# Attention on one core: K and Q kept in both halves of the partitions, products of scores with 64 rows

## The chip, the cores and the metric

The kernel runs on one core of a Trainium2 chip. The metric is the device time of one execution in microseconds (us), lower is better; for a kernel the median of its runs is given.

## What is computed

The program is one decoder layer: a gated delta rule with its projections and convolution, then cross attention of 1024 query rows (4 x 256 tokens) over 6404 keys (4 x 1601), then a feed-forward part with a 2:4 choice. The change lies in the cross attention, which has 16 heads of 16 numbers each:

```python
q = _fq_sym(q, axis=-1)
k = _fq_sym(k, axis=-1)
v = _fq_sym(v, axis=2)
attn = jnp.einsum('bhqd,bhkd->bhqk', q, k)
attn = jax.nn.softmax(attn.astype(jnp.float32), axis=-1)
attn = _fq_unsigned(attn, axis=-1)
out = jnp.einsum('bhqk,bhkd->bhqd', attn, v)
```

Here `_fq_sym` rounds to 8-bit steps with a sign, and `_fq_unsigned` rounds the weights of a row to 255 steps of its maximum.

## The kernel before

The phases of the layer follow each other; each is written engine by engine, and semaphores set the order between the engines. `phase_attention` comes after the phases that make keys, values and queries. Keys lie in DRAM (`k_dram`), 48 rows for each head: a key is held as three bfloat16 parts of 16 numbers, so a product of scores sums over KR = 48 rows. `Q3T`, `Vq` and `sq_all` lie in SBUF and hold queries (48 rows), values and the scales of the queries for all heads.

The work is cut into units. A unit is one tile of 128 queries of one head; there are 16 heads of 8 tiles, 128 units. The instructions of a pair of heads (UNITS = 16 units) are written out, the first and the last pair by themselves and the six pairs between in a loop (`each_pair`). For each head SP loads `K` (48 x 6404), `Q` (48 x 1024), `V` and `a_sq` into one of two sets of buffers; `load` issues these DMAs. The first two heads are loaded at the start, each later head while the one before it is worked on (`reload`). Rows 48 to 127 of K and Q are cleared once and stay zero, so that a product can use all 128 rows of the array.

The scores of a unit are computed twice. `find` (L1851) makes 512 keys at a time in a ring of three banks `a_ps`, and VectorE takes their maximum (L1954); after 13 groups `make_bias` turns the 13 maxima into the bias of the exponential. One unit later `score` (L1861) makes the same scores again, 1024 keys at a time by two products into one of two `e_ps`, and ScalarE takes the exponential from there and writes the rounded weights as 16-bit numbers into `prob` (L1929). SP issues a DMA that transposes `prob` in three pieces of 16 chunks into `pT` (L1821); TensorE turns the last three chunks itself (`turn_rest`, L1887). `weigh` (L1877) multiplies the chunks of `pT` by `V`: 16, 16 and 19 products of 16 columns, the last of the 19 over 4 keys only.

TensorE's order within a unit is fixed in `step`: for each group of 1024 keys first `score`, then the first `find` of a later group, then perhaps a `weigh`, then the second `find`. SP's queue holds loads and transposes in one order. When a head has been used up, its buffers are loaded again behind the transposes that stand ahead of the load in that order.

Of the kernel before, what the change touches and what calls it, by code (L numbers as in the profile page):

```python
# [17 lines left out]
P = 128  # L18
# [1249 lines left out]
KR = PARTS * HD  # L1268
# [423 lines left out]
BANK = 512  # L1692
GA = BANK
GE = 2 * BANK
AGROUPS = (KEYS + GA - 1) // GA
GROUPS = (KEYS + GE - 1) // GE
PER_T = GE // P
# [12 lines left out]
def phase_attention(nc, sem, consts, Q3T, sq_all, Vq, k_dram, att):  # L1710
# [4 lines left out]
    with ExitStack() as ctx:  # L1715
# [42 lines left out]
        def ga(k):  # L1758
            return slice(k * GA, min((k + 1) * GA, KEYS))
# [13 lines left out]
        def at(j, per_unit, i, k):  # L1773


            return j * (UNITS * per_unit) + per_unit * i + k
# [31 lines left out]
        @block.sync  # L1808
        def _(sp):
            def load(hh, par):  # L1810
                sp.dma_start(K[par][0:KR], k_heads[:, bass.ds(hh, 1), :].rearrange("r a k -> r (a k)")).then_inc(head_in[par], 16)
                sp.dma_start(Q[par][0:KR], Q3T[:, bass.ds(hh, 1), :].rearrange("r a k -> r (a k)")).then_inc(head_in[par], 16)
                sp.dma_start(V[par][:], Vq[:, bass.ds(hh, 1)].rearrange("p a c d -> p (a c) d")).then_inc(head_in[par], 16)
                sp.dma_start(sq[par][:], sq_all[:, bass.ds(hh, 1), :].rearrange("p a t -> p (a t)")).then_inc(head_in[par], 16)

            def turn(j, i, p):

                c0, c1 = piece_chunks(p)
                sp.wait_ge(e_read, at(j, GROUPS, i, PIECES[p][1]))
                reach(sp, pv_done, at(j, len(PIECES), i - 2, p + 1))  # L1820
                sp.dma_start_transpose(pT[parity(i)][:, c0:c1, :],  # L1821
                                       prob[parity(i)][:, c0 * P:c1 * P]).then_inc(turned[parity(i)][p], 16)

            def reload(j, hh, par):

                sp.wait_ge(pv_done, at(j, len(PIECES), NT * (par + 1), 0))
                load(hh, par)

            for i in range(2):
                sp.wait_ge(zeros_ready, i + 1)  # L1830
                load(i, i)
            sp.wait_ge(const_ready, 1)
            for j in range(NH // 2):
                for i in range(UNITS):
                    for p in range(len(PIECES)):
                        turn(j, i, p)
                    if i == 0 and j > 0:
                        reload(j - 1, 2 * j + 1, 1)
                    if i == NT and j < NH // 2 - 1:
                        reload(j, 2 * j + 2, 0)  # L1840

        @block.tensor
        def _(pe):
            def find(j, i, k):

                hp, t = head(i)
                if t == 0 and k == 0:
                    pe.wait_ge(head_in[hp], 64 * (j + 1 + i // UNITS))
                first = i % UNITS == 0 and k == 0
                reach(pe, a_read, at(j, AGROUPS, i, k if first else k - ARING + 1))  # L1850
                nc.tensor.matmul(a_ps[(i % UNITS + k) % ARING][:, 0:ga(k).stop - ga(k).start], Q[hp][:, t * P:(t + 1) * P],  # L1851
                                 K[hp][:, ga(k)], start=True, stop=True).then_inc(a_full, 1)

            def score(j, i, k):

                hp, t = head(i)
                reach(pe, e_read, at(j, GROUPS, i, k - 1))
                lo, hi = ge(k).start, ge(k).stop
                for s in range(lo, hi, BANK):
                    e = min(s + BANK, hi)  # L1860
                    last = nc.tensor.matmul(e_ps[(i + k) % 2][:, s - lo:e - lo], Q[hp][:, t * P:(t + 1) * P],  # L1861
                                            K[hp][:, s:e], start=True, stop=True)
                last.then_inc(e_full, 1)

            def weigh(j, i, p):

                hp, t = head(i)
                pe.wait_ge(turned[parity(i)][p], 16 * (same_parity(j, i) + 1))
                c0, c1 = piece_chunks(p)
                if p == 0:  # L1870
                    reach(pe, att_done, at(j, 1, i, 0))
                    pe.wait_ge(rest_read, at(j, 1, i, 1))
                if p == len(PIECES) - 1:
                    c1 = CH
                for c in range(c0, c1):
                    keys = min(P, KEYS - c * P)
                    last = nc.tensor.matmul(o_ps[:, 0:HD], pT[parity(i)][0:keys, c, :].bitcast(F16),  # L1877
                                            V[hp][0:keys, c, :], start=(c == 0), stop=(c == CH - 1))
                last.then_inc(pv_done, 1)

            def turn_rest(j, i):

                pe.wait_ge(e_read, at(j, GROUPS, i, GROUPS))
                reach(pe, att_done, at(j, 1, i, 0))
                for c in range(REST0, CH):
                    keys = min(P, KEYS - c * P)
                    last = nc.tensor.transpose(rest_ps[0:keys, c - REST0, :],  # L1887
                                               prob[parity(i)][:, c * P:c * P + keys].bitcast(BF16), identb[:])
                last.then_inc(rest_full, 1)

            pe.wait_ge(const_ready, 1)
            for k in range(AGROUPS):
                find(0, 0, k)
            for k in range(FIND_AHEAD):
                for a in a_groups(k):
                    find(0, 1, a)

            def step(j, s, i, k, more):
                if i < UNITS:
                    score(j, i, k)  # L1900
                turned_rest = lagging(j, s, REST_LAG)
                if turned_rest and turned_rest[1] == GROUPS - 1:
                    turn_rest(j, turned_rest[0])
                unit, group = found(s, more)
                if unit is not None:
                    find(j, unit, a_groups(group)[0])
                weighed = lagging(j, s, WEIGH_LAG)
                if weighed and piece_ending(weighed[1]) is not None:
                    weigh(j, weighed[0], piece_ending(weighed[1]))
                if unit is not None:  # L1910
                    for a in a_groups(group)[1:]:
                        find(j, unit, a)
            each_pair(pe, step, WEIGH_LAG)

        @block.scalar
        def _(act):
            act.wait_ge(const_ready, 1)

            def exponentials(j, i, k):

                hp, t = head(i)
                if k == 0:
                    act.wait_ge(bias_ready, at(j, 1, i, 1))
                    reach(act, sum_ready, at(j, 1, i - 1, 0))
                for p, (first, _) in enumerate(PIECES):
                    if k == first:
                        reach(act, turned[parity(i)][p], 16 * same_parity(j, i))
                act.wait_ge(e_full, at(j, GROUPS, i, k + 1))
                nc.scalar.activation(prob[parity(i)][:, ge(k)], e_ps[(i + k) % 2][:, 0:ge(k).stop - ge(k).start],  # L1929
                                     ACT.Exp, bias=bias[parity(i)][:, 0:1], scale=sq[hp][:, t:t + 1],  # L1930
                                     accum_out=sums[parity(i)][:, k:k + 1]).then_inc(e_read, 1)

            def keep_rest(j, i):

                act.wait_ge(rest_full, at(j, 1, i, 1))
                reach(act, pv_done, at(j, len(PIECES), i - 1, 0))
                whole, keys = KEYS // P - REST0, KEYS % P
                nc.scalar.copy(pT[parity(i)][:, REST0:REST0 + whole, :].bitcast(I32), rest_ps[:, 0:whole, :].bitcast(I32))
                nc.scalar.copy(pT[parity(i)][0:keys, CH - 1, :].bitcast(I32),
                               rest_ps[0:keys, whole, :].bitcast(I32)).then_inc(rest_read, 1)  # L1940

            def step(j, s, i, k, more):
                if i < UNITS:
                    exponentials(j, i, k)
                turned_rest = lagging(j, s, KEEP_LAG)
                if turned_rest and turned_rest[1] == GROUPS - 1:
                    keep_rest(j, turned_rest[0])
            each_pair(act, step, KEEP_LAG)

        @block.vector  # L1950
        def _(dve):
# [5 lines left out]
            def make_bias(j, i):  # L1957

                hp, t = head(i)
                if t == 0:  # L1960
                    dve.wait_ge(head_in[hp], 64 * (j + 1 + i // UNITS))
                dve.wait_ge(a_read, at(j, AGROUPS, i, AGROUPS))
                nc.vector.tensor_reduce(nmax[parity(i)][:], gmax[parity(i)][:], AX_X, ALU.max,
                                        negate=True).then_inc(max_ready, 1)
# [383 lines left out]
```

## Time and profile before

| | |
|---|---|
| median of 3 runs | 2904.11 us (2903.82 to 2907.34) |
| profiled execution | 2916.45 us |
| its span | 2914.7 us |
| TensorE busy (products) | 2529.9 us, 87% |
| VectorE busy | 2253.8 us, 77% |
| ScalarE busy | 1899.2 us, 65% |
| granted TensorE clock, mean | 0.952 |

Busy times are shares of the whole span, over phases with different limits; a busy TensorE counts a product from its start to its modelled end, and products overlap. The granted clock is a share of 2.4 GHz.

### The profile page before, as it was taken

What the parts mean: (1) busy time and instruction counts of PE and PEld (TensorE: products, weight loads), DVE (VectorE), ACT (ScalarE), POOL (GpSimd) and SP (SyncE); (2) the same over time, 40 slices, a digit from 0 to 9 for tenths busy, and PEclk for the clock granted to TensorE, in tenths of its full rate; (3) what the DMA queues carried; (4) which work ended last, traced back from release to release, by engine and by line L of the source; (5) the groups of instructions that cost most, each with busy time, mean ns of one, the idle gap of its engine ahead of it and who ended that gap; (6) DMA issues with size and microseconds to landing.
All of it is one profiled execution on the core that took longest, in us unless ns stands there. A gap on an engine that the chain in (4) does not pass through costs nothing. (4 is left out here: it accounts for less than half of the span.)

```text
span 2914.7 us, 63654 instructions
## 1 busy us (share of the span) xinstructions
PE 2529.9 (87%) x21550; PEld 1698.4 (58%) x21550; DVE 2253.8 (77%) x4558; ACT 1899.2 (65%) x4303; POOL 639.2 (22%) x963
## 2 busy tenths in 40 slices
PE   4899999999999999997883789989898989899777
PEld 3677777787777777786442344444444444444444
DVE  4577776666666776774996899989898989899756
ACT  3555545565555545552562699989898989899822
POOL 1444444433334444430660000000000000000000
PEclk7999999999999999998996899999999999999889
DMA  2000011010010011101330799999999999999810
GB/s 49 15 21 23 22 23 23 20 23 20 12 23 21 22 23 23 23 9 33 95 100 17 145 198 190 194 193 194 181 195 178 197 182 198 183 200 200 176 46 13
DMA packets 931984, 269.67 MB, mean 93 GB/s; under 512 B 885300, under 2 KB 924984, under 8 KB 930872
## 3 DMA queue, kind: packets, MB, share of 16 engines
q1 hardware_dynamic: 931640, 265.20, 46.2%
q8 instruction: 202, 3.31, 0.5%
q14 instruction: 142, 1.16, 0.1%
HBM read 43.72 MB, written 15.08 MB: 20 GB/s over the span
## 5 line engine op out<-in xcount | busy, mean ns | idle before, releaser
L1954 DVE TENSOR_REDUCE gmax<-a_ps 128x1 f32<-128x512 f32 (+1 forms) x1664 | 1003.4, 662 | 82.6 <-PE a_ps L1851 81.0
L1929 ACT ACTIVATE prob<-e_ps,bias,a_sq 128x1024 int16<-128x1024 f32 (+1 forms) x896 | 982.2, 1097 | 95.4 <-PE e_ps L1861 94.3
L1851 PE MATMUL a_ps<-K,Q 128*128 128x512 bf16 (+1 forms) x1664 | 571.7, 382 | 18.3 <-DMA a_sq<-sq_all 14.8
L1861 PE MATMUL e_ps<-K,Q 128*128 128x512 bf16 (+1 forms) x1664 | 510.3, 383 | 83.0 <-ACT prob L1929 46.5
L929 DVE SCALAR_TENSOR_TENSOR conv<-raw,cw,conv 128x1024 f32<-128x1024 f32 x192 | 255.7, 1333 | 94.2 <-ACT conv L755 92.3
L1861 PEld LDWEIGHTS e_ps<-K,Q 128*128 128x128 bf16 x1664 | 136.6, 98 | 289.6 <-ACT prob L1929 201.7
L1877 PEld LDWEIGHTS o_ps<-V,pT 128*128 128x128 f16 (+1 forms) x6528 | 228.4, 96 | 127.0 <-issue 44.7
L1877 PE MATMUL o_ps<-V,pT 128*128 128x16 bf16 (+1 forms) x6528 | 233.0, 170 | 40.4 <-DMA pT<-prob 39.8
L447 PE MATMUL pj<-xnT,wk 128*128 128x512 f32 x512 | 247.1, 624 | 23.1 <-issue 12.1
L1851 PEld LDWEIGHTS a_ps<-K,Q 128*128 128x128 bf16 x1664 | 153.6, 98 | 170.9 <-DVE gmax L1954 46.1
L754 ACT COPY raw<-pj 128x512 f32<-128x512 f32 x128 | 74.8, 584 | 247.2 <-PE pj L447 247.2
L1233 POOL TENSOR_TENSOR R<-T,last_e 128x512 f32<-128x512 f32 x32 | 32.6, 1039 | 671.4 <-DVE T L991 671.4
L447 PEld LDWEIGHTS pj<-xnT,wk 128*128 128x128 f32 x512 | 97.1, 198 | 123.3 <-issue 105.6
L1929 ACT ACTIVATION_READ_ACCUMULATOR prob<-e_ps,bias,a_sq 128x1 f32 x896 | 167.7, 187 | 0.0
L458 PE MATMUL pj<-wk,xnT 128*128 128x256 f32 x512 | 125.3, 388 | 0.0
L1225 POOL TENSOR_TENSOR lane_w<-lane_w,lane_t 128x15 f32<-128x15 f32 (+7 forms) x240 | 104.1, 434 | 38.1 <-DVE T L991 20.5
L1218 POOL TENSOR_TENSOR lane_t<-lane_w,lane_n 128x15 f32<-128x15 f32 (+7 forms) x240 | 100.8, 420 | 36.7 <-DMA lane_n<-lane_n_dram 17.8
L1053 DVE SCALAR_TENSOR_TENSOR x_sb<-ob,rr,x_sb 128x256 f32<-128x256 f32 x256 | 106.0, 475 | 2.9 <-PE ob L610 2.8
L765 ACT ACTIVATE sz<-pj 128x512 f32<-128x512 f32 x64 | 38.0, 593 | 103.6 <-PE pj L458 103.6
L458 PEld LDWEIGHTS pj<-wk,xnT 128*128 128x128 f32 x512 | 92.9, 191 | 11.9
L967 DVE TENSOR_SCALAR X<-bank 128x128 f32<-128x128 f32 x64 | 18.7, 292 | 98.9 <-PE bank L518 98.9
L1534 PE MATMUL kv_ps<-wkv,cxT 128*128 128x512 f32 (+1 forms) x204 | 93.5, 601 | 0.4 <-DVE Vf L1624 0.4
(251 smaller groups left out, 4592.4 us busy)
## 6 DMA issues: line engine op xcount, KB each, us to landing
wk<-in_L_attn_W_qkvz SPq DMA_DIRECT2D x16, 768.0 KB, 4.4
K<-k_parts SPq DMA_DIRECT2D x16, 600.4 KB, 6.9
k_parts<-k3T SPq DMA_DIRECT2D x25, 384.0 KB, 4.3
cx<-in_ctx SPq DMA_DIRECT2D x25, 256.0 KB, 4.2
pT<-prob SPq DMA_TRANSPOSE x384, 4.0
wo<-in_L_attn_W_out SPq DMA_DIRECT2D x16, 256.0 KB, 2.9
lane_n_dram<-NT SPq DMA_DIRECT2D x256, 8.0 KB, 1.5
V<-Vq SPq DMA_DIRECT2D x16, 204.0 KB, 7.4
```

What stands on the lines that cost most here:

```text
L447: last = nc.tensor.matmul(ps[:], wk[par][:, k, col:col + P], xnT[:, k, hf * 512:(hf + 1) * 512], start=(k == 0), stop=(k == KD - 1))
L458: last = nc.tensor.matmul(ps[:, b * HV * P:(b + 1) * HV * P], xnT[:, k, toks(c, b0 + b)], wk[par][:, k, 2 * P + HV * P:WCOLS], start=(k == ...
L929: nc.vector.scalar_tensor_tensor(conv[tile][:], raw[tile % 2][:, :, tap:tap + S], cw[par][:, tile, tap:tap + 1], conv[tile][:], ALU.mult, ...
L1053: last = nc.vector.scalar_tensor_tensor(rows, ob[b // 2][:, b % 2, :], rr[g][:, b:b + 1], rows, ALU.mult, ALU.add)
L1218: nc.gpsimd.tensor_tensor(product, lane_w[:, 0:r, j:j + 1].broadcast_to([P, r, t]), lane_n[:, j:j + 1, r:SUB].broadcast_to([P, r, t]), ALU ...
L1225: last = nc.gpsimd.tensor_tensor(lane_w[:, 0:r, r:SUB], lane_w[:, 0:r, r:SUB], product, ALU.subtract)
L1534: last = nc.tensor.matmul(kv_ps[c][0:rows, :], cxT[i % 2][c][:, kk, 0:rows], wkv[:, kk, :], start=(kk == 0), stop=(kk == KD - 1))
L1851: nc.tensor.matmul(a_ps[(i % UNITS + k) % ARING][:, 0:ga(k).stop - ga(k).start], Q[hp][:, t * P:(t + 1) * P], K[hp][:, ga(k)], start=True, ...
L1861: last = nc.tensor.matmul(e_ps[(i + k) % 2][:, s - lo:e - lo], Q[hp][:, t * P:(t + 1) * P], K[hp][:, s:e], start=True, stop=True)
L1877: last = nc.tensor.matmul(o_ps[:, 0:HD], pT[parity(i)][0:keys, c, :].bitcast(F16), V[hp][0:keys, c, :], start=(c == 0), stop=(c == CH - 1))
L1929: nc.scalar.activation(prob[parity(i)][:, ge(k)], e_ps[(i + k) % 2][:, 0:ge(k).stop - ge(k).start], ACT.Exp, bias=bias[parity(i)][:, 0:1], ...
L1954: nc.vector.tensor_reduce(gmax[parity(i)][:, k:k + 1], a_ps[(i % UNITS + k) % ARING][:, 0:ga(k).stop - ga(k).start], AX_X, ALU.max).then_i ...
```

## The change

K and Q are loaded twice, into rows 0 to 47 and into rows 64 to 111 (`COPIES`). A product of scores uses 64 rows of the array instead of 128: `find` takes the upper half for even groups of 512 keys and the lower for odd ones, `score` the same by the group of 512 keys (`TILES`). The zero rows beside the 48 stay. `e_full` now counts each product of `score` and not each 1024 keys, and ScalarE's wait counts so too. The products with V and the transposes on TensorE keep 128 rows. Nothing changes in the order of TensorE, VectorE and ScalarE.

```diff
+TILES = (slice(0, P // 2), slice(P // 2, P))
+COPIES = (slice(0, KR), slice(P // 2, P // 2 + KR))
+HEAD_IN = 16 * (2 * len(COPIES) + 2)
...
-                sp.dma_start(K[par][0:KR], k_heads[:, bass.ds(hh, 1), :].rearrange("r a k -> r (a k)")).then_inc(head_in[par], 16)
-                sp.dma_start(Q[par][0:KR], Q3T[:, bass.ds(hh, 1), :].rearrange("r a k -> r (a k)")).then_inc(head_in[par], 16)
+                for rows in COPIES:
+                    sp.dma_start(K[par][rows], k_heads[:, bass.ds(hh, 1), :].rearrange("r a k -> r (a k)")).then_inc(head_in[par], 16)
+                    sp.dma_start(Q[par][rows], Q3T[:, bass.ds(hh, 1), :].rearrange("r a k -> r (a k)")).then_inc(head_in[par], 16)
                 sp.dma_start(V[par][:], Vq[:, bass.ds(hh, 1)].rearrange("p a c d -> p (a c) d")).then_inc(head_in[par], 16)
...
-                nc.tensor.matmul(a_ps[(i % UNITS + k) % ARING][:, 0:ga(k).stop - ga(k).start], Q[hp][:, t * P:(t + 1) * P],
-                                 K[hp][:, ga(k)], start=True, stop=True).then_inc(a_full, 1)
+                rows = TILES[k % 2]
+                nc.tensor.matmul(a_ps[(i % UNITS + k) % ARING][:, 0:ga(k).stop - ga(k).start], Q[hp][rows, t * P:(t + 1) * P],
+                                 K[hp][rows, ga(k)], start=True, stop=True).then_inc(a_full, 1)
...
-                    last = nc.tensor.matmul(e_ps[(i + k) % 2][:, s - lo:e - lo], Q[hp][:, t * P:(t + 1) * P],
-                                            K[hp][:, s:e], start=True, stop=True)
-                last.then_inc(e_full, 1)
+                    rows = TILES[s // BANK % 2]
+                    nc.tensor.matmul(e_ps[(i + k) % 2][:, s - lo:e - lo], Q[hp][rows, t * P:(t + 1) * P],
+                                     K[hp][rows, s:e], start=True, stop=True).then_inc(e_full, 1)
...
-                act.wait_ge(e_full, at(j, GROUPS, i, k + 1))
+                act.wait_ge(e_full, at(j, AGROUPS, i, min(2 * k + 2, AGROUPS)))
```

The place in the program's order that moves is SP's queue at each reload. Before, one reload stands between two runs of 24 transposes (those of eight units):

```order
L1821 DMA_TRANSPOSE pT<-prob 128x16x128 x24
L1811 DMA K<-k_parts 48x6404
L1812 DMA Q<-Q3T 48x1024
L1813 DMA V<-Vq 128x816
L1814 DMA a_sq<-sq_all 128x8
L1821 DMA_TRANSPOSE pT<-prob 128x16x128 x24
```

In the changed kernel the same place reads (its lines stand four further down):

```order
L1825 DMA_TRANSPOSE pT<-prob 128x16x128 x24
L1815 DMA K<-k_parts 48x6404
L1816 DMA Q<-Q3T 48x1024
L1815 DMA K<-k_parts 48x6404
L1816 DMA Q<-Q3T 48x1024
L1817 DMA V<-Vq 128x816
L1818 DMA a_sq<-sq_all 128x8
L1825 DMA_TRANSPOSE pT<-prob 128x16x128 x24
```

Two more DMAs, a K and a Q, now stand ahead of the 24 transposes that follow the reload. The end of a unit on TensorE, with the numbers of the buffers, reads in both kernels as here in the one before (a find of the next unit, the 19 products with V, the second find, the next unit's first scores):

```order
L1861 MATMUL e_ps0<-K0,Q0 128x260
L65 REGISTER_ALU
L1851 MATMUL a_ps2<-K0,Q0 128x512
L1877 MATMUL o_ps<-V1,pT1 128x16 x19
L65 REGISTER_ALU
L1851 MATMUL a_ps0<-K0,Q0 128x512
L65 REGISTER_ALU
L1861 MATMUL e_ps1<-K0,Q0 128x512 x2
```

Nothing moved there. In the changed kernel the short product and the first find use the upper 64 rows, the 19 use 128 (the last of them 4), the second find uses the lower 64, and the two scores use the upper and the lower.

## Rows read from the trace of the kernel before

**Rows 1.** The page: span; busy time (share) and instructions of each engine.

```profile
span 2914.7 us, 63654 instructions
...
PE 2529.9 (87%) x21550; PEld 1698.4 (58%) x21550; DVE 2253.8 (77%) x4558; ACT 1899.2 (65%) x4303; POOL 639.2 (22%) x963
```

**Rows 2.** By stretch: length; PE, PEld, DVE, ACT, POOL busy; clock, DMA share, GB/s.

```profile
1607.00:1616.00 9.00, 0.00 (x0) 0.00 (x0) 3.86 (x7) 0.00 (x0) 0.00 (x0) 0.50 0.91 149
1616.00:2761.00 1145.00, 1016.94 (x10240) 524.98 (x10240) 1044.29 (x2175) 1031.85 (x2049) 0.00 (x0) 0.97 1.00 190
```

**Rows 3.** An undisturbed stretch of the attention stage, same columns.

```profile
2226.00:2274.00 48.00, 44.92 (x460) 23.60 (x459) 47.54 (x99) 46.91 (x95) 0.00 (x0) 1.00 0.96 190
```

**Rows 4.** VectorE's timeline: start, us, engine, line, operation, count.

```profile
2237.26 4.01 DVE L1954 TENSOR_REDUCE gmax<-a_ps 128x1 f32<-128x512 f32 x7
...
2241.50 0.22 DVE L1966 SCALAR_TENSOR_TENSOR bias<-nmax,a_sq,ln 128x1 f32<-128x1 f32 x1
2241.64 1.35 DVE L1954 TENSOR_REDUCE gmax<-a_ps 128x1 f32<-128x512 f32 x2
...
2242.99 1.28 DVE L1954 TENSOR_REDUCE gmax<-a_ps 128x1 f32<-128x512 f32 x2
```

**Rows 5.** Waits from 1720 to 2760 us: who for whom, total, times, longest.

```profile
DVE gmax L1954 <- PE a_ps L1851: 72.1, 56, 6.6
...
PE o_ps L1877 <- DMA pT<-prob: 34.3, 14, 4.0
PE e_ps L1861 <- issue: 20.8, 5, 5.9
```

**Rows 6.** SP's queue at one reload: start, us, DMA issued.

```profile
2207.34 0.57 SPq L1811 DMA_DIRECT2D K<-k_parts  x1
...
2209.94 12.79 SPq L1821 DMA_TRANSPOSE pT<-prob  x4
```

**Rows 7.** TensorE's first weights with V behind two reloads.

```profile
2219.48 0.56 PE L1877 MATMUL o_ps<-V,pT 128*128 128x16 bf16 x16 [4.00 <-DMA pT<-prob]
...
2287.66 0.48 PE L1877 MATMUL o_ps<-V,pT 128*128 128x16 bf16 x13 [1.66 <-DMA pT<-prob]
```

**Rows 8.** The reloads' DMAs: count, KB each, median us to landing.

```profile
K<-k_parts SPq DMA_DIRECT2D x14, 600.4 KB, 6.9
...
Q<-Q3T SPq DMA_DIRECT2D x14, 96.0 KB, 7.2
```

**Rows 9.** K's first load alone, a reload, transposes alone.

```profile
1608.40:1611.40 3.00, 0.00 (x0) 0.00 (x0) 2.76 (x3) 0.00 (x0) 0.00 (x0) 0.50 1.13 192
2208.90:2215.40 6.50, 6.04 (x60) 3.19 (x59) 6.43 (x15) 6.33 (x14) 0.00 (x0) 1.00 1.08 145
2227.00:2228.50 1.50, 1.50 (x11) 0.71 (x10) 1.50 (x4) 1.50 (x5) 0.00 (x0) 1.00 1.27 289
```

**Rows 10.** TensorE, sixteen products with V and the next start.

```profile
2236.65 0.55 PE L1877 MATMUL o_ps<-V,pT 128*128 128x16 bf16 x16
2237.06 0.38 PE L1851 MATMUL a_ps<-K,Q 128*128 128x512 bf16 x1
```

**Rows 11.** TensorE at the end of a unit, nineteen products with V.

```profile
2240.89 0.28 PE L1861 MATMUL e_ps<-K,Q 128*128 128x260 bf16 x1 [0.38 <-ACT prob L1929]
...
2241.23 0.71 PE L1877 MATMUL o_ps<-V,pT 128*128 128x16 bf16 x19
2241.87 0.39 PE L1851 MATMUL a_ps<-K,Q 128*128 128x512 bf16 x1
2242.10 0.59 PE L1861 MATMUL e_ps<-K,Q 128*128 128x512 bf16 x2
```

**Rows 12.** ScalarE over the same place.

```profile
2242.73 1.21 ACT L1929 ACTIVATE prob<-e_ps,bias,a_sq 128x1024 int16<-128x1024 f32 x1 [0.17 <-PE e_ps L1861]
```

**Rows 13.** Behind a stall, and a stretch behind the stage with little work.

```profile
2221.00:2223.00 2.00, 2.00 (x11) 0.80 (x10) 1.29 (x2) 1.59 (x3) 0.00 (x0) 0.50 1.20 270
2773.00:2784.00 11.00, 6.64 (x35) 5.27 (x33) 6.30 (x23) 4.50 (x12) 0.00 (x0) 0.97 0.21 67
```

More of the change, by code:

```diff
@@ L1847, in find @@
                 if t == 0 and k == 0:
-                    pe.wait_ge(head_in[hp], 64 * (j + 1 + i // UNITS))
+                    pe.wait_ge(head_in[hp], HEAD_IN * (j + 1 + i // UNITS))
                 first = i % UNITS == 0 and k == 0
                 reach(pe, a_read, at(j, AGROUPS, i, k if first else k - ARING + 1))
-                nc.tensor.matmul(a_ps[(i % UNITS + k) % ARING][:, 0:ga(k).stop - ga(k).start], Q[hp][:, t * P:(t + 1) * P],
-                                 K[hp][:, ga(k)], start=True, stop=True).then_inc(a_full, 1)
+                rows = TILES[k % 2]
+                nc.tensor.matmul(a_ps[(i % UNITS + k) % ARING][:, 0:ga(k).stop - ga(k).start], Q[hp][rows, t * P:(t + 1) * P],
+                                 K[hp][rows, ga(k)], start=True, stop=True).then_inc(a_full, 1)
             def score(j, i, k):
@@ L1960, in make_bias @@
                 if t == 0:
-                    dve.wait_ge(head_in[hp], 64 * (j + 1 + i // UNITS))
+                    dve.wait_ge(head_in[hp], HEAD_IN * (j + 1 + i // UNITS))
                 dve.wait_ge(a_read, at(j, AGROUPS, i, AGROUPS))
```

## Prediction

> **What bounds the kernel now.** I read the page first: a span of 2914.7 us in which TensorE is busy 87% and VectorE 77% [rows 1]. That average mixes stages, so I cut the span at the attention stage, the only one that the change touches: it starts to compute at 1616 us and ends at 2761 us, 1145 us in which TensorE is busy for 1017, VectorE for 1044 and ScalarE for 1032 [rows 2]. All three look nearly full, so the question is which one the others wait for.
>
> In an undisturbed stretch of 48 us VectorE is busy for 47.54 us, ScalarE for 46.91 and TensorE for 44.92 [rows 3]. VectorE runs 99 instructions there, 17 for each unit (a unit is one 128-query tile of one head: 13 group maxima and 4 small ones), so a unit takes 48 / (99/17) = 8.24 us. One unit on VectorE in order of time shows why: the maxima follow each other without a gap, seven in 4.01 us, and the bias and the next unit follow at once [rows 4]. The one soft place is the pair at 2241.64: two maxima in 1.35 us, where the next two take 1.28, so VectorE loses about 0.07 us per unit to TensorE. In the 48 us it is idle for 0.46 us in 5.8 units, 0.08 us per unit. If TensorE were infinitely fast, 128 units could give back 128 x 0.08 = 10 us. That is the ceiling of what faster products of scores bring in steady work.
>
> The rest of the stage is stalls: 1145 - 128 x 8.24 = 90 us. The waits from 1720 to 2760 us say what they are [rows 5]: TensorE waited 34.3 us, in 14 waits, for the transposed weights pT that a DMA brings, 20.8 us, in 5 waits, for nothing that the profile shows (at the boundaries of the loop, which the change doesn't touch), and VectorE 72.1 us for TensorE; the 72.1 - 34.3 - 20.8 = 17 us that are left are slow restarts. The DMA waits belong to the reloads of K, Q, V and a_sq, once per head. At the one at 2207.34, SP issues four loads, and then four DMA transposes take it 12.79 us, about 3.2 each [rows 6]; in steady work three are issued per 8.24 us unit. They queue behind the load, so at 2219.48 TensorE has stood for 4.00 us; the mildest reload that I found, at 2287.66, still cost 1.66 us [rows 7]. So every reload uses up all its slack already, and what is added to it is added to the time.
>
> **The change, part by part.**
>
> *The copies.* Every load now issues K and Q twice. There are 14 reloads in the stage, and the second copies carry 600.4 + 96.0 KB, 713 thousand bytes, each time [rows 8]. How long does that occupy the queue? The trace has three rates [rows 9]. The first load of K alone, with nothing else in flight, moves 192 GB/s: 713 / 192 = 3.7 us. A whole load inside the stage moves 145: 4.9 us. The transposes reach 289, the best rate in the stage: 2.5 us. I take 4.2 us, between the first two, which are rates of loads in rows of this size. Since no slack is left, 14 x 4.2 = 58.8 us (bounds 14 x 2.5 = 35 and 14 x 4.9 = 69).
>
> The Trainium skill ("DMA: Bandwidth & Descriptors", Specifications) gives a limit of about 358 GB/s for HBM on one core and 435 for the fabric. By these the copies would take an estimated 615/358 + 98/435 = 1.9 us, some 29 us over the stage and its start. This trace's loads reach about half of that limit, 192, and the measurement decides.
>
> *The start.* TensorE does nothing from 1607 to 1616 us, while the first heads are loaded [rows 2]. The first product waits for all of head 0, whose load grows by the same bytes, at the rate of the first load 3.7 us (2.5 to 4.9). I add 3.8.
>
> *Two more issues on SP per load*, 0.6 us each [rows 6], lie under the load, which the transposes behind them wait for anyway: nothing; without that cover, 14 x 1.2 = 17 us.
>
> *The products.* Their number, columns and order stay. What changes is that a product now uses 64 rows, alternately of the upper and the lower half. No row here shows two half-array products side by side, so I bound it. At best two run at once and a pair costs the array 0.22 us, about the pitch of one (two take 0.59 from the first start, one 0.39), instead of twice that; at worst nothing overlaps [rows 11]. Against that stands a cost of switching between products of 128 rows and smaller ones. The trace shows one: the last of the 19 products of weights with V has 4 rows. Sixteen such products take 0.41 us to the next start, 19 take 0.64 [rows 10, 11]. Three more at 0.41/16 would be 0.08, so going in and out of the smaller size costs 0.16 us, 0.08 per switch. Per unit the new kernel enters and leaves 128 rows four times (three groups of weights, one of transposes); two of the leavings exist already, so six switches are new: 0.5 us of TensorE per unit.
>
> The Trainium skill ("TensorEngine Tiling (Array Packing)", Key Properties) says that changing the tiling mode drains TensorE, which speaks against this change. The row of 0.16 us agrees that there is such a cost and gives its size.
>
> What reaches the end of the unit? TensorE holds about 7.2 us of work per 8.24 us unit (26 products of scores at 0.22 at most, and 0.41 + 0.41 + 0.64 of weights with V). Without overlap it becomes 7.7, still under the unit. But one chain is tight: when ScalarE frees a bank, at 2240.89, a short product of scores follows, a find, the 19, the find that VectorE waits for, and two products that ScalarE waits 0.17 us for [rows 11, 12]. With overlap this chain gets 0.22 shorter at its last product and 0.08 longer at the entry into the 19; VectorE's find lies behind the switch but ahead of the gain. I take nothing. Bounds: the whole idle time of VectorE, -10 us, and a chain longer by 0.16, 128 x 0.16 = +20 us.
>
> *After a stall* the clock falls to its lower level, 1.2 GHz (granted 0.50 from 2221 to 2223 us) [rows 13]. A longer stall brings more of that, and pairs that overlap make it cheaper; I leave both out.
>
> *The sum.* 58.8 + 3.8 + 0 = 62.6 us. The profiled execution took 2916.45 us (span 2914.7), so it would become 2979; the median of the runs shown is 2904.11, 0.4% lower, and I count from it: **2966 us**. A measurement of this kernel can tell about 0.2%, 6 us, from no change.
>
> **The rivals.**
>
> *Nothing overlaps, and the switches lengthen the unit*, on top of the copies: 2904 + 62.6 + 10 to 20 = 2977 to 2987 us. For it: VectorE already waits behind the 19. Against it: TensorE has 1 us to spare per unit.
>
> *The clock falls.* Half the rows at work for a smaller share of the time could leave the array at 1.2 GHz. For it: nothing in this trace but the falls behind stalls. Against it: between 2773 and 2784 us TensorE is busy for only 60% and the granted clock is 0.97 [rows 13]. The price would be large: even with overlap a unit's 16 starts (10 pairs, and 6 products alone) at 0.43 and twice the 1.5 us come to some 10 us, 128 x 2 = 250 us: about 3220.
>
> *The copies are hidden.* If the loads wait for latency and not for the engines, a second K travels beside the first. For it: 145 GB/s in the load against 289 of the transposes. Against it: the DMA share is 1.08 in that stretch, and the transposes stand behind the load. The time would then be 2904, with the chain's change some 2898 to 2910: the same.
>
> *Faster.* The copies hidden for the most part, while the shorter pairs take away VectorE's 0.08 us per unit and half of the 17 us of slow restarts: -10 - 8 = -18, and 2886 to 2898 us with 0 to 12 us of copies. For it: TensorE's two products are what ScalarE waits for. Against it: the reloads have no slack. It decides where the second copies delay the first transpose behind them by less than (18 - 6) / 14 = 0.9 us.
>
> **How the numbers follow.** Copies on the path, products neutral: 0.66. The switches on top: 0.12. The clock falls: 0.04. Hidden: 0.08. Faster: 0.10. The predicted time is that of the first. Its own range goes from 35 + 2.5 - 10 = +28 to 69 + 4.9 + 0 = +74: 2932 to 2978. To hold eight in ten it takes in the switches too: 2930 to 2990. Slower 0.82, same 0.08, faster 0.10.
>
> **What would show it.** Right: TensorE's waits for pT grow from 34 to about 34 + 55 us; the transposes behind a reload come some 4 us later; the unit in an undisturbed stretch stays within 0.15 us of 8.24 and VectorE stays full there; starts of the two products of a pair lie close together. Wrong: reload waits as before (copies hidden), a unit well under 8.1 us (VectorE was not the bound), or a granted clock below 0.9 in the stage. I would be most wrong if the second load runs at the transposes' rate, or if the longer stall is shared with one that is there anyway.

## The result and the profile after

The changed kernel takes 3021.76 us (median of 4 runs, 3016.98 to 3026.44) against 2905.73 for the one before on the same chip: a ratio of 1.0385, interval 1.0364 to 1.0406, slower by some 112 us by the ratio (116 between the medians). I had forecast slower, by 62 us, with a range that ended at 2990.

The page of the changed kernel (busy time by engine, then the granted clock in 40 slices, then the groups of products; the last figures of a group are TensorE's idle time ahead of it and what ended most of it):

```profile
span 3024.7 us, 63686 instructions
...
PE 2602.8 (86%) x21550; PEld 1621.7 (54%) x21550; DVE 2270.7 (75%) x4558; ACT 1925.8 (64%) x4303; POOL 644.6 (21%) x963
...
PEclk9999999999999999998966657656657556657789
...
L1856 PE MATMUL a_ps<-K,Q 64*128 64x512 bf16 (+1 forms) x1664 | 714.5, 532 | 30.7 <-DMA a_sq<-sq_all 18.9
...
L1882 PE MATMUL o_ps<-V,pT 128*128 128x16 bf16 (+1 forms) x6528 | 245.1, 173 | 87.0 <-DMA pT<-prob 86.4
```

The same two lines of the page before:

```profile
PEclk7999999999999999998996899999999999999889
...
L1877 PE MATMUL o_ps<-V,pT 128*128 128x16 bf16 (+1 forms) x6528 | 233.0, 170 | 40.4 <-DMA pT<-prob 39.8
```

Two things stand out. The products with V now wait 86.4 us for the transposes over the whole span, where they waited 39.8. And the granted clock, which was near 1 through the attention stage, lies at 0.5 to 0.7 in all its slices (the span's slices 22 to 38). The engines' busy shares tell of neither.

The stage as a whole, then a stretch without reloads at the lower clock and one at the higher (columns as in [rows 2]):

```profile
1616.00:2874.00 1258.00, 1089.64 (x10240) 446.77 (x10240) 1061.38 (x2177) 1057.94 (x2049) 0.00 (x0) 0.64 0.95 182
```

```profile
2205.00:2238.00 33.00, 32.90 (x278) 12.01 (x275) 29.89 (x61) 29.63 (x58) 0.00 (x0) 0.50 0.82 177
2287.00:2296.00 9.00, 7.93 (x103) 4.30 (x99) 8.89 (x20) 8.96 (x20) 0.00 (x0) 1.00 1.10 196
```

The stage grew from 1145 to 1258 us with a mean clock of 0.64 where it was 0.97. At the lower level (0.50, 1.2 GHz) TensorE is never idle, VectorE stands for a tenth of the time, and 61 of its instructions in 33 us make a unit of 33 / (61/17) = 9.2 us: TensorE sets the pace. At the higher level (1.00, 2.4 GHz) VectorE is full again, as in [rows 3]. The kernel swings between the two: from one bias of VectorE to the next, the 17 units that ran wholly at the higher level took 8.13 us (median; 8.19 in the kernel before), the 33 wholly at the lower 9.32, and the rest saw both.

The waits from 1720 to 2860 us, to be laid beside [rows 5] (total, times, longest):

```profile
DVE gmax L1959 <- PE a_ps L1856: 161.1, 160, 8.5
...
PE o_ps L1882 <- DMA pT<-prob: 84.9, 22, 8.7
...
PE e_ps L1867 <- issue: 18.1, 5, 4.8
```

VectorE waits for TensorE 160 times where it did 56 times: the new waits are short ones, of 1.3 us or less, at the lower clock (some 150 of them, about 57 us together). The long ones are the reloads and the five waits on issue. One reload, SP's queue and then TensorE behind it, beside [rows 6, 7]:

```profile
2181.49 1.77 SPq L1815 DMA_DIRECT2D K<-k_parts  x1
...
2183.92 0.59 SPq L1815 DMA_DIRECT2D K<-k_parts  x1
...
2186.11 0.63 SPq L1818 DMA_DIRECT2D a_sq<-sq_all  x1
2186.85 23.16 SPq L1825 DMA_TRANSPOSE pT<-prob  x7
```

```profile
2198.13 0.59 PE L1882 MATMUL o_ps<-V,pT 128*128 128x16 bf16 x16 [6.70 <-DMA pT<-prob]
```

TensorE stood 6.70 us here, where the reloads of before that I showed cost 1.66 and 4.00.

Last, TensorE in a unit at the lower clock:

```profile
2215.41 0.59 PE L1892 MATMUL o_ps<-a_identb,prob 128*128 128x128 bf16 x3
2215.94 0.61 PE L1856 MATMUL a_ps<-K,Q 64*128 64x512 bf16 x2
2216.34 0.64 PE L1867 MATMUL e_ps<-K,Q 64*128 64x512 bf16 x2
2216.76 0.63 PE L1856 MATMUL a_ps<-K,Q 64*128 64x512 bf16 x1
2217.32 0.60 PE L1882 MATMUL o_ps<-V,pT 128*128 128x16 bf16 x16
2217.86 0.60 PE L1856 MATMUL a_ps<-K,Q 64*128 64x512 bf16 x1
```

Two products take 0.61 us from the first start to the last end where one takes 0.63: the halves do run side by side, and the next pair starts 0.40 us after. The Trainium skill ("TensorEngine Tiling (Array Packing)", Key Properties) states that tiles work independently and in parallel; this trace agrees, 0.61 for two against 0.63 for one. The find at 2216.76 is followed by the weights only 0.56 us later: the entry into 128 rows costs 0.16 at this clock over the pair's 0.40, about 0.13 over the 0.43 from one product to the next at this clock without overlap (as in the run with the upper half alone below).

### The profile page after: what moved, and what is told of

It reads as the page before. It is cut to its first block and busy times, and to the rows that moved or that the text cites. A ratio compares the mean times of both kernels' runs of the same rounds, so it can differ in the third digit from the quotient of the medians.

```text
span 3024.7 us, 63686 instructions
## 1 busy us (share of the span) xinstructions
PE 2602.8 (86%) x21550; PEld 1621.7 (54%) x21550; DVE 2270.7 (75%) x4558; ACT 1925.8 (64%) x4303; POOL 644.6 (21%) x963
## 5 line engine op out<-in xcount | busy, mean ns | idle before, releaser
L1959 DVE TENSOR_REDUCE gmax<-a_ps 128x1 f32<-128x512 f32 (+1 forms) x1664 | 1020.4, 664 | 177.9 <-PE a_ps L1856 173.5
L1856 PE MATMUL a_ps<-K,Q 64*128 64x512 bf16 (+1 forms) x1664 | 714.5, 532 | 30.7 <-DMA a_sq<-sq_all 18.9
L1867 PE MATMUL e_ps<-K,Q 64*128 64x512 bf16 (+1 forms) x1664 | 621.3, 535 | 57.3 <-ACT prob L1934 34.6
L1882 PEld LDWEIGHTS o_ps<-V,pT 128*128 128x128 f16 (+1 forms) x6528 | 207.1, 101 | 279.2 <-issue 203.4
L1882 PE MATMUL o_ps<-V,pT 128*128 128x16 bf16 (+1 forms) x6528 | 245.1, 173 | 87.0 <-DMA pT<-prob 86.4
L1856 PEld LDWEIGHTS a_ps<-K,Q 64*128 64x128 bf16 x1664 | 150.7, 103 | 235.2 <-DVE gmax L1959 178.7
L1867 PEld LDWEIGHTS e_ps<-K,Q 64*128 64x128 bf16 x1664 | 108.6, 104 | 194.6 <-ACT prob L1934 142.2
```

Source lines behind the costliest of these rows:

```text
L1959: nc.vector.tensor_reduce(gmax[parity(i)][:, k:k + 1], a_ps[(i % UNITS + k) % ARING][:, 0:ga(k).stop - ga(k).start], AX_X, ALU.max).then_i ...
```

## The experiments

Ratios are to the kernel before on the same chip, with a 95% interval; chips differ by some 10 us. The times beside them are medians, whose quotient can differ from the ratio by some 0.3%.

**The copies alone.** K's copy goes where Q is zero, Q's copy into a spare tile, and the products keep 128 rows:

```diff
+                sp.dma_start(K[par][P // 2:P // 2 + KR], k_heads[:, bass.ds(hh, 1), :].rearrange("r a k -> r (a k)")).then_inc(head_in[par], 16)
+                sp.dma_start(Q2[par][P // 2:P // 2 + KR], Q3T[:, bass.ds(hh, 1), :].rearrange("r a k -> r (a k)")).then_inc(head_in[par], 16)
```

> The kernel before with the added loads alone: K's copy goes to rows 64 to 111, where Q is zero, Q's copy to a tile that nobody reads; all products keep 128 rows. Theory of two costs (the copies behind each reload about 50 us, the lower granted clock of the stage about 60 us more): 2950 to 2960 us, TensorE's waits for pT at 75 to 90 us from 1720 us to the stage's end, mean clock of the stage at 0.93 or more, undisturbed units at 8.2 us. Rival, it all comes from the loads (longer stalls pull the clock down, and TensorE doesn't get out of it): about 3015 us and a clock of 0.65 in the stage. Rival, the loads are hidden: 2905 us.

Measured: 1.0281 (1.0250 to 1.0313), 2992 us against 2918. The stage, and its waits:

```profile
1616.00:2831.00 1215.00, 1010.22 (x10049) 528.15 (x10240) 1046.53 (x2178) 1033.42 (x2049) 0.00 (x0) 0.93 1.00 188
```

```profile
PE o_ps L1880 <- DMA pT<-prob: 96.8, 16, 8.3
```

The clock holds at 0.93, and the waits for pT grow from 34.3 to 96.8 us; over the whole span, by the pages, it is 39.8 against 97.7:

```profile
L1880 PE MATMUL o_ps<-V,pT 128*128 128x16 bf16 (+1 forms) x6528 | 233.7, 170 | 98.4 <-DMA pT<-prob 97.7
```

The copies are a cost of their own, 74 us between the medians and 82 by the ratio. That is well above the 2950 to 2960 us that I expected, and the waits are above my 75 to 90. The longer stalls do not drag the clock down: that rival is out.

**The half-array products alone.** Both copies for the first two heads only; the lower half then works on old keys:

```diff
-            def load(hh, par):
-                for rows in COPIES:
+            def load(hh, par, copies=COPIES):
+                for rows in copies:
...
-                load(hh, par)
+                load(hh, par, COPIES[:1])
```

> The changed kernel, but only the first two heads get their lower copies; at reloads K and Q are loaded into the upper rows alone, as before. The lower half then works on old keys and queries, so half of the scores belong to another head. Theory of two costs: 2960 to 2975 us, the stage's clock at 0.6 to 0.75, units at 8.1 us where the granted clock is 1.0 and about 9.3 where it is 0.5, waits for pT at 30 to 45 us. Rival, it all comes from the loads: 2905 us and a clock of 0.95. Rival, the switches between 64 and 128 rows cost the time and not the clock: 2960 us with units at 8.6 us where the clock is 1.0.

Measured: 1.0179 (1.0145 to 1.0214), 2969 us against 2918.

```profile
1616.00:2814.00 1198.00, 1094.58 (x10240) 446.42 (x10240) 1061.55 (x2177) 1058.85 (x2049) 0.00 (x0) 0.64 0.96 182
```

```profile
PE o_ps L1882 <- DMA pT<-prob: 20.8, 18, 2.9
```

The clock is at 0.64 as in the changed kernel, without any load added at the reloads (the two at the start are doubled). Its units at the higher clock are as short as before; one of them, from bias to bias, at a granted clock of 1.00:

```profile
2774.60 0.22 DVE L1971 SCALAR_TENSOR_TENSOR bias<-nmax,a_sq,ln 128x1 f32<-128x1 f32 x1
...
2782.73 0.22 DVE L1971 SCALAR_TENSOR_TENSOR bias<-nmax,a_sq,ln 128x1 f32<-128x1 f32 x1
```

That is 8.13 us (14 such units, median 8.12), where the third theory had 8.6: the time that the switches take is not what costs, the lower clock is. The waits for pT fell, from 34.3 to 20.8 us, against the 30 to 45 that I expected; longer units leave the queue more slack, which fits but was not tried by itself. The two parts together cost less than one by one: by the medians 74 + 51 = 125 us alone and 116 together, by the ratios 82 + 52 = 134 and 112. On top of the copies the products of 64 rows add some 30 us (1.0385 against 1.0281).

**The upper half alone**, no copies, no overlap:

```diff
-TILES = (slice(0, P // 2), slice(P // 2, P))
-COPIES = (slice(0, KR), slice(P // 2, P // 2 + KR))
+TILES = (slice(0, P // 2), slice(0, P // 2))
+COPIES = (slice(0, KR),)
```

> No copies; every product of scores uses the 64 rows of the upper half, so no two of them can run side by side. TensorE then has as much to do per unit as before, with half of the rows at work in the products of scores. If the lower clock came with the overlap of two halves (TensorE done sooner, then waiting), the clock of the stage stays at 0.9 or more here and the time is 2905 to 2925 us (the switches of 0.08 us, some on the chain at the end of a unit). If it came with products of 64 rows as such, the clock falls to 0.5 in the stage, a unit takes 26 x 0.43 + 3 = 14 us, and the time is about 3650 us.

Measured: 1.2051 (1.2015 to 1.2086), 3513 us.

```profile
1616.00:3357.00 1741.00, 1719.32 (x10239) 645.03 (x10237) 1137.37 (x2177) 1099.48 (x2049) 0.00 (x0) 0.50 0.60 125
```

TensorE has hardly a pause, 1719 of 1741 us busy, and yet it stays at 0.50 from end to end; a unit takes 1741 / 128 = 13.6 us, a little less than the 14 that I expected. What the lower clock came with is not a TensorE that finishes sooner.

**Less work at 128 rows.** The products for the exponential make half of their columns:

```diff
-                    e = min(s + BANK, hi)
-                    last = nc.tensor.matmul(e_ps[(i + k) % 2][:, s - lo:e - lo], Q[hp][:, t * P:(t + 1) * P],
-                                            K[hp][:, s:e], start=True, stop=True)
+                    e, half = min(s + BANK, hi), s + BANK // 2
+                    last = nc.tensor.matmul(e_ps[(i + k) % 2][:, s - lo:half - lo], Q[hp][:, t * P:(t + 1) * P],
+                                            K[hp][:, s:half], start=True, stop=True)
...
```

Two more lines make the other halves in the first two units, as products of 64 zero rows.

> The kernel before with 128 rows and no copies, but the products for the exponential make 256 of each 512 columns only (all of them for the first two units); ScalarE reads the rest as the first units left it, so half of the weights are wrong. TensorE's work per unit falls from 7.2 to about 5.9 us, near that of the changed kernel. If the lower clock came with less work for TensorE beside the same VectorE, it falls here as well: 0.6 to 0.75 in the stage, and a unit at the lower clock takes 10 us or more, 3000 us or above. If it came with half-array products, the clock stays at 0.95 and the time within 10 us of 2905.

Measured: 0.9985 (0.9966 to 1.0004), no change.

```profile
1616.00:2761.00 1145.00, 927.63 (x10074) 506.90 (x10263) 1039.12 (x2176) 1039.49 (x2049) 0.00 (x0) 0.93 1.00 190
```

TensorE is busy for 928 us in the stage in place of 1017, and the clock stays at 0.93. Together with the upper half alone: with products of 64 rows the granted clock was 0.50 or 0.64, with products of 128 rows 0.93 to 0.97, whether TensorE had more to do or less. Within this run the first two units, the only ones with products of 64 rows, say the same. From 1616 to 1640 us, here and then in the kernel before:

```profile
1616.00:1640.00 24.00, 23.47 (x61) 5.79 (x62) 18.17 (x33) 10.78 (x17) 0.00 (x0) 0.50 0.37 79
```

```profile
1616.00:1640.00 24.00, 19.10 (x97) 6.42 (x98) 22.43 (x42) 14.41 (x26) 0.00 (x0) 0.92 0.52 104
```

The last of these products starts at 1650.55 us and the clock rises at 1654.2, 39 us behind the first find; in the five runs with 128 rows alone it rose 3 to 12 us behind it. The run also shows once more that TensorE's work is not what the stage waits for.

**Products added.** 18 products of 128 rows per unit into unread columns of the changed kernel, in three places like this:

```diff
+                if p == len(PIECES) - 1:
+                    for _ in range(6):
+                        last = nc.tensor.matmul(o_ps[:, 64:64 + P], identb[:], identb[:], start=True, stop=True)
                 last.then_inc(pv_done, 1)
```

> The changed kernel with 18 more products per unit, of 128 rows and 128 columns into columns that nobody reads, six each ahead of the first weights with V, behind the last, and ahead of TensorE's own transposes. They take 1 us of TensorE per unit at 2.4 GHz and 2 us at 1.2. If more products of 128 rows keep the clock up, the stage's clock rises from 0.64 to 0.9 or more, units go back to 8.2 to 8.3 us, and the time falls by 50 us or more from the changed kernel. If the clock stays at 0.65 or falls, the added work lands on TensorE, which sets the pace there: units at the lower clock go from 9.3 to 11 us, and the time rises by 100 us or more.

Measured: 1.0735 (1.0701 to 1.0770), about 100 us over the changed kernel.

```profile
1616.00:2974.00 1358.00, 1158.86 (x12544) 605.12 (x12544) 1058.87 (x2178) 1046.59 (x2049) 0.00 (x0) 0.80 0.88 168
```

Neither outcome as I had put it: the clock rose, from 0.64 to 0.80, but the time rose as well. Even units wholly at the higher clock took 8.73 us (20 of them, median) in place of 8.13, and in one of these, from 2883.10 to 2891.90 us, TensorE was busy for 7.62 of 8.80 us: it was not full, so what the added products lengthen is the chain through the unit. This is no way back.

Products of 64 rows always came with switches between 64 and 128 rows, and no run has the one without the other. This run has the same switches in each unit and more products of 128 rows, and its clock is higher, which speaks for the rows and against the switches as what goes with the lower clock; it does not prove it.

**The loads spread**, first in the kernel before: K in four blocks, and one DMA of the load behind each transpose.

```diff
...
+                        if p == len(PIECES) - 1 and i == NT and j < NH // 2 - 1:
+                            sp.wait_ge(pv_done, at(j, len(PIECES), NT, 0))
+                            pending = load_parts(2 * j + 2, 0)
+                        if pending:
+                            pending.pop(0)()
```

> The kernel before, with each head's load cut into seven DMAs (K in four blocks of 1601 keys, Q, V, a_sq) and one of them issued behind each of seven transposes in a row, in place of one load ahead of them all. Theory (a reload costs because the transposes queue behind all of it, and the queue has slack between transposes): TensorE's waits for pT fall from 40 us to under 10, the stage by 35 to 45 us, 0.985 to 0.988 of the kernel before. Rival (the time of the DMA engines is what is short): waits stay near 40 us and the time is the same.

Measured: 0.9874 (0.9847 to 0.9900), 2874 us against 2912.

```profile
1610.00:2711.00 1101.00, 1004.30 (x10236) 519.82 (x10235) 1041.39 (x2175) 1029.01 (x2049) 0.00 (x0) 0.98 1.03 197
```

```profile
PE o_ps L1885 <- DMA pT<-prob: 7.0, 10, 1.6
```

The waits for pT fall from 34.3 to 7.0 us with the same bytes moved: what cost the time was the order in one queue, not the engines' capacity.

**The same in the changed kernel**, twelve DMAs behind twelve transposes.

> The changed kernel with its load cut in the same way into twelve DMAs behind twelve transposes in a row. Theory of two costs: this takes away the cost of the copies and of the old reloads alone: waits for pT from 86 us to under 15, the unit stays at 8.7 to 8.8 us and the stage's clock at 0.65, so 40 to 50 us above its own counterpart without copies' cost: 1.01 to 1.02 of the kernel before. Rival (the stalls hold the clock down): clock 0.95 and 0.985 to 0.99 of the kernel before.

Measured: 1.0079 (1.0052 to 1.0105), 2935 us.

```profile
1616.00:2778.00 1162.00, 1075.03 (x10237) 443.40 (x10237) 1057.68 (x2175) 1055.32 (x2049) 0.00 (x0) 0.67 1.01 196
```

```profile
PE o_ps L1889 <- DMA pT<-prob: 3.9, 7, 0.9
```

Behind the reloads the copies now cost nothing that shows, and what is left beside the spread kernel before, 1162 - 1101 = 61 us of the stage (1.0079 / 0.9874, 2.1%), is the price of the products of 64 rows: the clock at 0.67. The ratio lies a little under the 1.01 to 1.02 that I expected. That the stalls held the clock down is ruled out again.

**The loads issued by GpSimd** in the kernel before, four whole DMAs per head:

```diff
+        @block.gpsimd
+        def _(pool):
...
+            for h in range(2, NH):
+                pool.wait_ge(pv_done, len(PIECES) * NT * (h - 1))
+                load(h, h % 2)
```

> The kernel before with the same four DMAs per load, issued by GpSimd, which has nothing to do in this stage, as soon as the head's buffers are free; SP issues transposes alone. Theory (transposes wait because they stand behind the load in one queue): both go side by side, each transpose in that time takes longer, waits for pT fall from 40 us to 10 to 25, and the time to 0.988 to 0.995 of the kernel before. Rival (the engines' time is short whichever queue): waits stay near 40 us and the time is the same.

Measured: 1.0195 (1.0166 to 1.0224), slower, which neither side had expected.

```profile
PE o_ps L1874 <- DMA pT<-prob: 72.4, 13, 9.9
```

The row has 13 waits, one per reload in the window, 5.6 us each: the transposes came later still beside a load from another queue than behind one in their own. The load was slower too, with a median of 10.6 us from issue to landing for its last DMA, a_sq, where it was 6.9. Why was not tried.

**Spread, and the loop written out**, in the kernel before:

```diff
-            body(0, True)
-            with engine.Fori(1, NH // 2 - 1) as j:
+            for j in range(NH // 2 - 1):
                 body(j, True)
```

> The kernel with 128 rows and spread loads, and with all eight pairs of heads written out in place of the loop over six of them. If the 18 us in 5 waits of TensorE on nothing that the profile shows belong to the loop's boundaries, they go, with the slow restart behind each: 20 to 30 us less than with the loop, about 0.977 to 0.981 of the kernel before. Rival: the longer program pays as much for bringing in its instructions, and the time stays at 0.987.

Measured: 0.9795 (0.9773 to 0.9816), 2846 us against 2906, the fastest version.

```profile
1610.00:2695.00 1085.00, 999.47 (x10240) 511.54 (x10240) 1050.23 (x2186) 1025.27 (x2049) 0.00 (x0) 0.99 0.99 201
```

```profile
DVE gmax L1961 <- PE a_ps L1858: 1.2, 7, 0.2
```

VectorE waits 1.2 us in all for TensorE between 1720 us and the end of the stage. TensorE's waits on nothing that the profile shows, in the spread kernel still

```profile
PE e_ps L1869 <- issue: 18.4, 5, 4.3
```

are gone with the loop. The stage is then 128 units of VectorE's own length, 128 x 8.24 = 1055 us, its start and its end (the window opens 9 us ahead of the first product). This is the pace of [rows 3] without a stall, reached by two edits that leave the products alone.

## Why the prediction was wrong

*VectorE as the bound of the unit*: right at the higher clock only. There a unit takes 8.13 us, only 0.06 less than before although pairs overlap; taking away TensorE's work changes nothing (0.9985), and without stalls the stage is 128 units of VectorE. My 7.2 us of TensorE's work per unit left out its three transposes; its busy time in [rows 3] is 44.92 / 48 of a unit, 7.7 us.

*The copies*: right in mechanism, too low in size. I took 4.2 us per reload; the copies alone lengthened the waits for pT from 39.8 to 97.7 us over the span, 58 us or 4.1 per reload, where I had 58.8. TensorE's wait for the first load grew from 14.8 to 21.6 us in that run and to 18.9 in the changed kernel, where I had 3.8 more. That makes 65 us, and the profiled run is 65 above the median of before. The median of its runs is 74 above and the ratio gives 82, so 62.6 was short by some 11 to 19 us. The slow restarts, which I left out, may be part of it; no run shows them apart. That a reload has no slack left was right as well, but it is a property of the queue's order: spread, the copies fit into the gaps.

*Overlap and switches*: the halves do overlap, and a switch costs about the 0.08 us that I read, 0.10 at the higher clock by the find at 2289.93 of the changed kernel below.

```profile
2289.93 0.39 PE L1856 MATMUL a_ps<-K,Q 64*128 64x512 bf16 x1
2290.25 0.56 PE L1882 MATMUL o_ps<-V,pT 128*128 128x16 bf16 x16
2290.74 0.39 PE L1856 MATMUL a_ps<-K,Q 64*128 64x512 bf16 x1
```

From the find's start to that of the weights it is 0.32 us in place of 0.22, and from there to the next find 0.49 in place of 0.41.

*"I take nothing"* for what the products do to the unit: this is the step that failed. It held only at 2.4 GHz. The products of 64 rows brought the clock to 0.64 in the mean of the stage, and a unit at the lower level is bound by TensorE, 9.3 us. In place of 0 the price is 61 us by the two spread kernels, 51 by the half-array products alone, and some 30 on top of the copies. A granted clock below 0.9 in the stage stood among my signs of being wrong, and it came. I had the mechanism as a rival, with 0.04, and two faults in it. I set its price for a clock that never comes back, 250 us, so that nothing stood between 0 and 250; the real kernel swings between the levels, and at 9.32 us a unit even a clock that never rose would cost about 128 x 1.13 = 145 us, an estimate. And I argued against it with a stretch in which TensorE was busy for 60% at 0.97 [rows 13]. Those were products of 128 rows, so the row did not bear on the question; the run with fewer columns says the same of 128 rows, and the upper half alone says the opposite of 64.

*The range* did not hold the time because the terms of the products were taken at the clock of before. The copies alone, at 1.0281, come to 2986 us, near its end at 2990; the products' share lies beyond. With the clock's 60 us in the upper bound it would have held.

## What to carry to other kernels

Before making an engine faster, find in one unit's timeline which engine has no gap; here VectorE had none, and halving TensorE's work could win 10 us of 2900 at most. Look in the queue, not only at bytes: loads ahead of transposes cost TensorE waits of 40 us and their copies 58 more, and the same bytes between the transposes 5 to 8 (whole spans). When a change alters the shape of TensorE's products, take the granted clock as a term of the sum with its own run, since prices read at one clock don't hold at the other.

## What the runs showed of the hardware

Products that use 64 of the 128 rows went with a lower granted clock: 0.50 through 1741 us in which TensorE was busy for 1719, 0.64 to 0.67 with two halves in turn, against 0.93 to 0.99 where the products of scores used 128 rows, 80 of them zeros. Whether the rows themselves or the switches of size that come with them lower it was not separated. Loads of 904 KB issued by GpSimd delayed the transposes of SP's queue more (72.4 us in 13 waits) than loads that stood ahead of them in that queue (34.3 us in 14).
